# Four graph attention layers: counts as logarithms, own banks for heads, scores as rows

## The edit

- `cnt` becomes max(count, 1), its logarithm is taken once for the GAT layers and once for the RGAT layers and added to the mask. The exponential then holds the count, and ScalarE's exponential sums its own output. The product with the counts is gone.
- `score` loads the attention vectors as weights and moves the turned rows (256 columns) past them. The result is a row of scores for each vector, kept in `tmp`. Small matmuls turn these rows into columns for ScalarE's bias, and `row` spreads them from 2 x heads partitions.
- In the layer with four heads, rows, turned weights and sums have PSUM banks of their own, there are two copies of the turned weights, all later rows follow the first turned weights, and the sums of a head follow the turned weights of the next one.
- ELU is done head by head.

```diff
-    jobs += [f"X.{name}.{rels - 1}", f"{name}.row0"]
+    jobs += [f"X.{name}.{rels - 1}"] + [f"{name}.row{h}" for h in range(min(heads, 2))]
     for h in range(heads):
-        jobs += [f"{name}.row{h + 1}"] * (h + 1 < heads) + [f"{name}.pt{h}", f"{name}.sum{h}"]
+        jobs += [f"{name}.pt{h}"] + [f"{name}.row{a}" for a in range(2, heads)] * (h == 0) + [f"{name}.sum{h - 1}"] * (h > 0)
+    jobs += [f"{name}.sum{heads - 1}"]
     return jobs + ["ranks"] * (name == "gat1")
...
         escs = g(4608, 2, 2, NREL * N)
-        pt = g(7680, 2 * NREL, N)
+        pts = [g(7680, 2 * NREL, N), cnt.rearrange("p t (a b) -> p (t a) b", b=N)]
+        low = g(9984, NT, H4)
...
         def score_out(name, k):
 
-            return ps[:, 4 * (job(f"X.{name}.{k}") % 2) + 3, 0:NT * ATTVEC].rearrange("p (t v) -> p t v", t=NT)
+            return ps[0:2 * ATT[name][1], 4 * (job(f"X.{name}.{k}") % 2) + 3, 0:N]
...
+        def score_columns(name):
+
+            rels, v = ATT[name][0], 2 * ATT[name][1]
+            o = ps[:, 4 * (job(f"X.{name}.{rels - 1}") % 2) + 3, N:N + NT * rels * v]
+            return o.rearrange("p (t k v) -> p t k v", t=NT, k=rels)
+
+        def score_rows(name, k):
+
+            t, a = ((0, H4), (0, H4 + N), (1, H4))[k]
+            return tmp[0:2 * ATT[name][1], t, a:a + N]
+
+        def row_out(name, h):
+
+            if ATT[name][1] == 1:
+                return flat(job(f"{name}.row{h}"), D)
+            return ps[:, 2 * (h % 2):2 * (h % 2) + 2, :].rearrange("p b c -> p (b c)")[:, 0:D]
+
+        def pt_out(name, h):
+
+            w = 2 * ATT[name][0] * N
+            if ATT[name][1] == 1:
+                return flat(job(f"{name}.pt{h}"), w)
+            return ps[:, 4:7, :].rearrange("p b c -> p (b c)")[:, 0:w]
+
+        def sum_out(name, h, t, q, m):
+
+            if ATT[name][1] == 1:
+                return ps[:, 4 * (job(f"{name}.sum{h}") % 2) + 2 * t + q, 0:m]
+            return ps[:, 7, t * N:t * N + m]
...
                 for k in range(rels):
                     u = unit(f"{name}.{k}")
                     split_to(u + 1, 1)
+                    if k == 0 and name in ("gat1", "rgat1"):
+                        act.wait_ge(once_here, 1 + (name == "rgat1"))
+                        times = nat[:, :, N:2 * N] if name == "gat1" else cnt[:]
+                        act.activation(times, times, ACT.Ln).then_inc(log_here, 1)
                     take(f"{name}.{k}", xr[:, k, 0])
                     if k:
                         turned_back(k - 1)
                 turned_back(rels - 1)
+                act.activation(b2e[:], onec[:, 0:1], ACT.Exp)
...
-                        wait_scores(act, name)
+                        act.wait_ge(cols_here, n + 1)
...
-                            ins = act.activation(esc[:, t, k * N:(k + 1) * N], flat(job(f"{name}.row{h}"), w)[:, k * N:(k + 1) * N],
+                            ins = act.activation(esc[:, t, k * N:(k + 1) * N], row_out(name, h)[:, k * N:(k + 1) * N],
...
                     for t in range(NT):
                         e = escs[:, h % 2, t, 0:w]
                         act.wait_ge(max_here, NT * hh + t + 1)
-                        act.activation(e, e, ACT.Exp, bias=mxs[:, hh % 3, t, 0:1]).then_inc(p_here, 1)
...
+                        act.activation(e, e, ACT.Exp, bias=mxs[:, hh % 3, t, 0:1], accum_out=mxs[:, hh % 3, t, 2:3]).then_inc(p_here, 1)
+
+                def elu_exp(h):
+                    act.wait_ge(elu_in, h + 1)
+                    act.activation(low, low, ACT.Exp).then_inc(elu_exp_here, 1)
+
+                for h in range(min(heads, 2)):
+                    scores(h)
                 exps(0)
-                if heads > 1:
-                    scores(1)
                 for h in range(heads):
                     ready(act, f"{name}.pt{h}")
 
-                    if h:
-                        ready(act, f"{name}.sum{h - 1}")
-                    act.activation(pt[:, 0:2 * rels].rearrange("p a b -> p (a b)"),
-                                   flat(job(f"{name}.pt{h}"), 2 * rels * N), ACT.Copy).then_inc(act_took, 1)
+                    if h >= 2:
+                        ready(act, f"{name}.sum{h - 2}")
+                    act.activation(pts[h % 2][:, 0:2 * rels].rearrange("p a b -> p (a b)"), pt_out(name, h), ACT.Copy).then_inc(act_took, 1)
+                    if 0 < h and h + 2 < heads:
+                        scores(h + 2)
                     if h + 1 < heads:
                         exps(h + 1)
-                    if h + 2 < heads:
-                        scores(h + 2)
-                if name == "rgat1":
-                    for t in range(NT):
-                        act.wait_ge(elu_in, t + 1)
-                        act.activation(escs[:, 0, t], escs[:, 0, t], ACT.Exp).then_inc(elu_exp, 1)
+                    if h == 0 and heads > 2:
+                        scores(2)
+                    if heads > 1 and h:
+                        elu_exp(h - 1)
+                if heads > 1:
+                    elu_exp(heads - 1)
...
                     step(dve.tensor_scalar(m1, c1, 0.0, NO_EDGE, ALU.is_equal, ALU.mult))
-                    counts, mask = c1, m1
+                    dve.tensor_scalar(c1, c1, 1.0, None, ALU.max).then_inc(once_here, 1)
+                    times, mask = c1, m1
...
                     step(dve.tensor_scalar(nat[:], cnt[:], 0.0, NO_EDGE, ALU.is_equal, ALU.mult))
-                    counts, mask = cnt, nat
+                    dve.tensor_scalar(cnt[:], cnt[:], 1.0, None, ALU.max).then_inc(once_here, 1)
+                    times, mask = cnt[:], nat
...
                 def keep_scores(k):
 
                     dve.wait_ge(scored, rels_before(name) + k + 1)
-                    dve.tensor_copy(sc[:, :, k, 0:2 * heads], score_out(name, k)[:, :, 0:2 * heads]).then_inc(sc_here, 1)
+                    dve.tensor_copy(score_rows(name, k), score_out(name, k)).then_inc(sc_here, 1)
 
                 for k in range(rels):
                     u = unit(f"{name}.{k}")
                     split_to(u + 1, 1)
+                    if k == 0 and name in ("gat1", "rgat1"):
+                        dve.wait_ge(log_here, 1 + (name == "rgat1"))
+                        step(dve.tensor_tensor(mask[:] if name == "rgat1" else mask, mask[:] if name == "rgat1" else mask, times, ALU.add))
                     take(f"{name}.{k}", xr[:, k, 1])
                     if k:
                         turned_back(k - 1)
...
                 turned_back(rels - 1)
                 for k in range(max(rels - 2, 0), rels):
                     keep_scores(k)
+                dve.wait_ge(turned_scores, n + 1)
+                dve.tensor_copy(sc[:, :, 0:rels, 0:2 * heads], score_columns(name)).then_inc(cols_here, 1)
...
+                        step(dve.tensor_tensor_reduce(e, e, mask[:, t, 0:w], 1.0, LOWEST, ALU.add, ALU.max, mx[:, t, 1:2]))
...
-                def weigh(h):
+                def invert(h):
 
                     hh = base + h
                     mx = mxs[:, hh % 3]
-                    for t in range(NT):
-                        e = escs[:, h % 2, t, 0:w]
-                        dve.wait_ge(p_here, NT * hh + t + 1)
-                        dve.tensor_tensor_reduce(e, e, counts[:, t, 0:w], 1.0, 0.0, ALU.mult, ALU.add, mx[:, t, 2:3]).then_inc(pw_here, 1)
-                    dve.wait_ge(pw_here, NT * (hh + 1))
+                    dve.wait_ge(p_here, NT * (hh + 1))
                     if not gat:
                         step(dve.tensor_scalar(mx[:, :, 2], mx[:, :, 2], Z_EPS, None, ALU.add))
                     step(dve.reciprocal(mx[:, :, 3], mx[:, :, 2]))
...
-                            o, i, b = tmp[:, t, h * c:(h + 1) * c], ps[:, 4 * (j % 2) + 2 * t, 0:c], brow[:, h * c:(h + 1) * c]
+                            o, i, b = tmp[:, t, h * c:(h + 1) * c], sum_out(name, h, t, 0, c), brow[:, h * c:(h + 1) * c]
...
-                maxima(0)
-                weigh(0)
-                if heads > 1:
-                    maxima(1)
+                def elu_low(h):
+
+                    c = D // heads
+                    dve.tensor_scalar(low, tmp[:, :, h * c:(h + 1) * c], 0.0, None, ALU.min).then_inc(elu_in, 1)
+
+                def elu_rest(h):
+
+                    c = D // heads
+                    here = tmp[:, :, h * c:(h + 1) * c]
+                    dve.wait_ge(elu_exp_here, h + 1)
+                    ins = dve.scalar_tensor_tensor(here, low, -1.0, here, ALU.add, ALU.max)
+                    if h + 1 < heads:
+                        step(ins)
+                    else:
+                        ins.then_inc(rows_here, NT)
+
+                for h in range(min(heads, 2)):
+                    maxima(h)
                 for h in range(heads):
-                    if h + 1 < heads:
-                        weigh(h + 1)
-                    sums(h)
                     if h + 2 < heads:
                         maxima(h + 2)
+                    invert(h)
+                    sums(h)
```

(126 more changed lines are left out.)

## What the kernel has to compute

```python
def rgat_conv(x, W, q, k, b, src, dst, etype, heads, out_ch, n_nodes):
    xr = jnp.einsum('nd,rdf->rnf', x, W)          # three relations
    qi = xr[etype, dst] @ q                       # one score per head
    kj = xr[etype, src] @ k
    alpha = jax.nn.leaky_relu(qi + kj, 0.2)
    m = segment_max(alpha, dst)
    e = jnp.exp(alpha - m[dst])
    z = segment_sum(e, dst)
    a = e / (z[dst] + EPS)
    msg = (a[:, :, None] * xr[etype, src].reshape(-1, heads, out_ch)).reshape(-1, heads * out_ch)
    return segment_sum(msg, dst) + b

h = rgat_conv(x, W1, q1, k1, b1, src, dst, etype, 4, 192, n)
h = jax.nn.elu(h)
out = rgat_conv(h, W2, q2, k2, b2, src, dst, etype, 1, 768, n)
```

## Where the time went without the edit

| what | value |
|---|---|
| time, median of 3 runs | 1200.28 us (1197.78 to 1205.99) |
| time of the profiled execution | 1207.15 us |
| span of the profiled execution | 1205.2 us |
| TensorE matmul busy | 1076.1 us (89%) |
| TensorE weight load busy | 875.9 us (73%) |
| VectorE busy | 787.9 us (65%) |
| ScalarE busy | 537.8 us (45%) |
| GpSimd busy | 190.3 us (16%) |
| chain that ended last | TensorE 61%, VectorE 27%, ScalarE 4% |
| of it, line 1744 (sums) | 4% |
| of it, line 1698 (scores) | 3% |
| of it, line 1720 (rows) | 1% |

### Its profile

One profiled execution on the slowest core, in us unless ns is written; L12 is line 12 of the kernel. 1 busy time (PEld: TensorE's weight loads), 2 busy tenths in 40 slices (PEclk: granted clock), 3 DMA queues, 4 the chain that ended last, 5 costly groups with the idle time before them and its releaser, 6 DMA issues.

```text
span 1205.2 us, 16535 instructions
## 1 busy us (share of the span) xinstructions
PE 1076.1 (89%) x6086; PEld 875.9 (73%) x6086; DVE 787.9 (65%) x1114; ACT 537.8 (45%) x518; POOL 190.3 (16%) x183
## 2 busy tenths in 40 slices
PE   5778999999889998998988799699879997999895
PEld 3448997644479885444887699689769995666795
DVE  7997633899954348998645543744257657888455
ACT  2235333788733238886322243533213334555341
POOL 3430000000000000000000387700010005555000
PEclk9999999999989999999989797999789998999998
DMA  6418462654244536442422151024296566888330
GB/s 202 135 48 289 139 205 94 164 135 107 53 157 158 183 136 152 107 106 61 166 79 92 40 166 46 2 92 157 6 32 218 196 206 217 278 280 281 116 111 26
DMA packets 74819, 163.87 MB, mean 136 GB/s; under 512 B 26274, under 2 KB 32240, under 8 KB 74608
## 3 DMA queue, kind: packets, MB, share of 16 engines
q1 hardware_dynamic: 45472, 122.67, 33.0%
q0 software_dynamic: 8912, 33.96, 9.3%
q10 hardware_dynamic: 20368, 6.29, 4.0%
HBM read 151.75 MB, written 8.18 MB: 133 GB/s over the span
## 4 chain that ended last, share of the span: by engine, by line
PE 61%; DVE 27%; ACT 4%; issue 3%; DMA 3%; SPq 1%; POOL 0%; ACTq 0%; DVEq 0%
PE ps L1467 34%; DVE G L1125 11%; PE ps L1806 7%; DVE raw L1125 5%; PE ps L1744 4%; PE ps L1531 3%; PE ps L1698 3%; PE ps L1604 3%; PE ps L1796 2%; PE ps L1521 1%; PE ps L1685 1%; DVE wlo L976 1%; DMA raw<-in_weights 1%; PE ps L1720 1%; DVE G L1038 1%
## 5 line engine op out<-in xcount | busy, mean ns | idle before, releaser
L976 DVE TENSOR_TENSOR wlo<-raw,whi 128x1536 fp32r<-128x1536 f32 x108 | 189.5, 1758 | 161.2 <-ACT whi L708 160.0
L708 ACT ACTIVATE whi<-raw 128x1536 fp32r<-128x1536 f32 x108 | 160.4, 1487 | 213.9 <-PE ps L1467 188.4
L1467 PE MATMUL ps<-whi,thi 128*128 128x384 f32 x672 | 175.9, 343 | 15.6 <-DVE tlo L990 9.0
L1467 PE MATMUL ps<-wlo,thi 128*128 128x384 f32 x672 | 174.2, 340 | 0.0
L1467 PE MATMUL ps<-whi,tlo 128*128 128x384 f32 x672 | 173.9, 340 | 0.0
L1125 DVE TENSOR_TENSOR G<-G 128x1536 f32<-128x1536 f32 x88 | 149.0, 1767 | 0.0
L1467 PEld LDWEIGHTS ps<-whi,thi 128*128 128x128 f32 x672 | 123.4, 193 | 20.0 <-issue 16.5
L828 ACT ACTIVATE G<-ps 128x1536 f32<-128x1536 f32 x88 | 123.2, 1452 | 19.9 <-PE ps L1622 19.9
L1467 PEld LDWEIGHTS ps<-whi,tlo 128*128 128x128 f32 x672 | 124.5, 192 | 0.0
L1467 PEld LDWEIGHTS ps<-wlo,thi 128*128 128x128 f32 x672 | 124.5, 192 | 0.0
L1622 PEld LDWEIGHTS ps<-R 128*128 128x128 f32 x512 | 78.7, 190 | 55.0 <-issue 30.8
(11 more groups left out here) (208 smaller groups left out, 1407.8 us busy)
## 6 DMA issues: line engine op xcount, KB each, us to landing
raw<-in_weights SPq DMA_DIRECT2D x108, 768.0 KB, 4.4
G<-in_L_gnn_query_embs SPq DMA_DIRECT2D x64, 192.0 KB, 5.1
R<-qg_parts SPq DMA_DIRECT2D x32, 192.0 KB, 3.9
R<-hg_parts SPq DMA_DIRECT2D x24, 192.0 KB, 3.1
G<-slot_dst SPq DMA_DIRECT2D x23, 192.0 KB, 4.7
G<-in_edge_attr_T SPq DMA_DIRECT2D x22, 147.0 KB
G<-in_query_T SPq DMA_DIRECT2D x2, 768.0 KB, 4.9
qg_parts<-R ACTq DMA_DIRECT2D x2, 768.0 KB, 7.5
```

The source lines that it names most:

```text
L708: act.activation(whi[:, p % PIECES], raw[:, p % PIECES], ACT.Copy).then_inc(w_hi, 1)
L976: dve.tensor_tensor(wlo[:, p % PIECES], raw[:, p % PIECES], whi[:, p % PIECES], ALU.subtract).then_inc(w_lo, 1)
L1467: ins = pe.matmul(o[h], lhs[:, t * P:(t + 1) * P], w[:, i, kk, h * HALF:(h + 1) * HALF], start=first, stop=last)
```

## Timing with the edit

Change in run time: -1.3%.

The changed kernel takes 1186.22 us (median of 8 runs, 1179.58 to 1191.76), the kernel before 1203.23 us (8 runs, 1195.68 to 1210.64). The ratio is 0.9867, with a 95% interval of 0.9831 to 0.9904: about 16 us or 1.3% less. The prediction was 1187 us.

A forecast was written before the change was run, and what follows sets the result against it. The prediction took waits through TensorE in scoring and a loop of engines in the heads as the bound, VectorE limiting the new heads. Terms: 10 + 8 - 4 - 1 = 13 us less, giving 1187 us, range 1177 to 1197.

The forecast's parts named there:

- Scoring gains nothing by itself, but may keep the clock: Scorings of the three-relation layers: about 2.8 us at full clock, no gain alone; a kept clock counted at 60%, about 8 us.
- the better of its two cases: Three-relation layers: longer streams keep the clock at 2.4 GHz; two scorings and a row give back about 6 us per layer.
- Turn to columns and its copy: After the scorings: turning score rows to columns and copying them adds about 1 us in each of four layers.
- Heads, 37 us for what took 47 us: Heads: separate banks and weight copies take the row and the copy's wait out of the loop, 10 us less.
- VectorE does not become the limit: Denies the claim for the heads that VectorE becomes the limit, near 6.8 us a head with sums and ELU.
- Counts' pass against read-outs and logarithm: Last and GAT layers: dropped pass saves 1 us and 0.5 each; read-outs and logarithm about cancel it; summed as 1 more.
- The rival on record: Whole kernel slower, 1213 us: clock stays at 1.2 GHz, 256-column streams stall, table loads undo the heads' gain; slower 0.04.

## Looking back

### Why the prediction came out right, and which of its steps did not

The main cause of the measured outcome is TensorE's clock in the scorings. Before, the second and third scoring of each three-relation layer ran at a granted clock of 0.50 (1.2 GHz) and took 4.9 and 5.3 us; in the change they run at 1.00 and take 2.7 to 2.8 us. The scoring stretches of the two layers fell from 16.88 to 12.00 us each, together 9.8 us. The cause is shown by a kernel that keeps the old scoring with all its loads and only streams the same attention vectors again and again, 128 columns a matmul: its scoring stretches are 11.6 us at clock 1.00, and it took 1191.54 us against 1200.08 us, with nothing of the change in it. With the old scoring and rows and all else of the change, longer streams alone made 1177.4 us of 1193.54 us. The second cause is the separate banks, the second copy and the new order in the four heads: the stretch from rows to the next layer fell by 4.8 us, and it rises by 5.6 us when these alone are put back.

- **Scoring gains nothing by itself, but may keep the clock; 8 us, as 60% of about 12.** Right in mechanism, and the better of its two cases came, so the term was 4.6 us short. I read the new scoring as 2.8 us at full clock; it takes 2.69 to 2.76 us, where the old one took 2.58 us at full clock. With the clock kept, the scorings of the two layers gave 9.8 us and their first rows 2.8 us (1.65 and 1.40 us in place of 2.92 and 2.91): 12.6 us, against the 12 of the case in which the clock holds. TensorE was busy for 5.26 of 5.40 us while its clock stood at 0.50, mostly with loads of 128 columns and streams of 2 or 8. "The Trainium skill", page "TensorE: Matmul & The Clock Gate", section "What's actually happening", says that a monitor sets the clock by how busy the engine has been. By the busy share of the profile the trace does not show this: it was 5.26 of 5.40 us at a clock of 0.50, and 9.58 of 10.20 us at 1.00 with the longer streams.
- **Turn to columns and its copy, 4 us more.** Right in size. Against a kernel that has all else of the change, but the old rows over 128 partitions and the old scoring with long streams, the change has 0.5 us more in each scoring stretch (two copies of 0.42 us on the chain instead of 0.18). From there to the first scores it has 3.15 instead of 1.64 us in `rgat1` and 2.93 instead of 1.64 us in `rgat2`. With 0.5 us in each of the two GAT layers that is 4.8 us.
- **Heads, 37 us for what took 47 us: 10 us less.** This is the step that failed, by half. From the start of the scores to the next layer it was 792.69 - 745.32 = 47.4 us before and is 779.92 - 737.56 = 42.4 us now, 5.0 us less. The order of the heads does gain: with the old banks, order and single copy put back, the stretch from rows to the next layer takes 51.13 instead of 45.51 us. With only the second copy taken away it takes 57.56 us. Two things were wrong.
  - VectorE does not become the limit. I had 6.8 us a head for it, 27 us for four. From the first turned weights to the end of the last sums it takes 29.3 us (746.19 to 775.51), and the chain there goes through TensorE's turns and sums and through ScalarE's copies, scores and exponentials; of VectorE it holds two reads of 0.43 us. VectorE was busy for 17.1 us of the 32.8 us from 746.2 to 779.0 us. In the kernel with the old rows and long streams, where the clock is 1.00 throughout, the heads still take 40.1 us from the scores to the next layer (774.29 - 734.15), 7.2 us less than before and not 10.
  - I took the clock for granted behind the scorings. From 734.4 to 746.2 us it is 0.70 to 0.72: two rows take 4.17 us, and 24 fillers 6.11 us and end 1.7 us behind the exponentials that they were to bridge (746.19 against 744.48). With 12 fillers fewer the stretch is 1.45 us shorter. With the old rows over 128 partitions and long streams in the scorings the clock is 1.00 throughout, and the heads take 40.1 instead of 42.4 us: the clock and the fillers are 2.2 us of the 5 us that were missing.
- **Counts' pass against read-outs and logarithm, 1 us more.** The sign was wrong, and the text had said that the two about cancel, which is 0 and not 1. The two kernels with long streams, one with nothing else of the change and one with all of it but its scorings and rows, differ by 0.9 us less from rows to normalisation in the last layer, and by 0.5 us less in each GAT layer, about the pass of 0.96 and two of 0.43 us. The logarithm's passes on ScalarE (0.63 and 1.49 us) stand beside the products of a layer and are not on the chain. VectorE's addition of the logarithm to the mask is on it ahead of the first GAT layer, with 0.6 us, and not in `rgat1`. In the change itself the last layer shows nothing of the gain: the fillers end last there in the profiled execution, 1.1 us behind the exponentials (842.97 against 841.84), and the turn to columns takes the rest.
- **Not in the sum.** The first GAT layer became 1.5 us shorter, from 21.01 to 19.51 us, since its 15 fillers at 320 ns ended last before, at a clock of 0.50 from 621.2 to 627.5 us. The kernel before with only the streams made longer has this too (19.49 us), so it is the clock once more.

So the total was right partly by luck. The heads gave 5 us less than forecast, and the scorings with their rows, the GAT layer and the counts' pass gave more. The forecast was 13 us less than 1200.28 us; measured were 17.0 us between the medians, or 16 us by the ratio, from a kernel before whose median of 8 runs is 1203.23 us. A gain 4 us larger and a start 3 us higher nearly cancel in the 1187 us. The rival on record, a clock that stays at 1.2 GHz with the logarithm's table loads holding up the weight splits, did not come: the table loads stand at 611.36, 618.30, 693.56 and 728.95 us, none of them on the chain. Its 1213 us are not worked out either: without the gains the terms that had a price give 1205 us, and the other 8 us had none.

What stays open is what drops the clock behind the new scorings: the scorings themselves with their weights of 8 columns, the turn to columns, or the rows, and whether it is the few partitions or columns at all. The one kernel that kept the clock at 1.00 there with all else of the change had none of the three. In `rgat1` the fall came in all four kernels with the new scoring and rows (0.70 to 0.73). In `rgat2` the same turn and row were followed by 0.78 in the change, and by 1.00 with the old heads put back in `rgat1`, so there it varies.

The stretches outside the two layers differ between executions too. The same instructions ahead of `rgat1` ended at 722.41 us in the change, and at 718.84, 722.05 and 717.21 us in the kernels with old heads, fewer fillers and one copy. From the normalisation to the end the profiles span 320.5 to 323.9 us with the same instructions, and the products between `rgat1` and `rgat2` took 1.6 us more in the profile of before than in all others. These parts of the 20.8 us between the spans are not claimed.

### What to carry to other kernels

Where TensorE is busy and its matmuls still take twice their time, look at the granted clock of that stretch: here loads with a few columns streamed behind them did not hold it. Streaming more columns, even the same ones again, can be cheaper than fewer: at full clock 128 columns instead of 8 cost a scoring 0.1 to 0.35 us of 2.58 us, and they saved 2.4 us where the clock had been at 0.50. After a change of the clock in one stage, count again the fillers behind it, and see what the next stage does to the clock: a gain in one place can be spent in the next. A deeper pipeline needs all its buffers; the new order with one of them missing was slower than the old order (57.56 against 51.13 us). Before a limit is named for a new order, add up each engine's work along the chain: here ScalarE's copies, scores and exponentials and TensorE's turns and sums were the longer way, not VectorE's two long passes.

### What the runs showed of the hardware

- A scoring of twelve matmuls, each a load of 128 columns and a stream of 8, ran at a granted clock of 0.50 with TensorE busy for 5.26 of 5.40 us. With 128 columns streamed it ran at 1.00, in 2.93 instead of 5.3 us.
- New scorings (weights of 8 columns) at 1.00, followed by a turn and rows on 8 partitions, came with a fall of the clock to 0.72 from 734.4 us in `rgat1`. In `rgat2`, with 2 in place of 8, turn and row ran at 1.00, and the fillers from 835.3 us on at 0.78; with the old heads put back in `rgat1` the same stretch of `rgat2` stayed at 1.00. Long-stream scorings with rows over 128 partitions at the same place left it at 1.00 in both layers.
- A sum taken by ScalarE's exponential adds an instruction of 0.19 us that reads the accumulator.
- Logarithm and exponential each brought a table load of 1.28 us, at 611.36 and 618.30 us ahead of the first GAT layer. "The Trainium skill", page "ScalarE: Activation LUTs", section "What ACT_TABLE_LOAD costs", gives about 1283 ns for one load, and the trace agrees.
